# Attended product of a query stage as three float32r products, with squares summed by ScalarE

**Profile.** The page is one execution under the profiler, slowest core; times in us unless marked ns, Lnnn a source line. Parts: engine busy times, 40 slices in busy tenths (PEclk is TensorE's granted clock), DMA queues, the critical chain, the costliest instruction groups (busy, mean ns, idle before and its releaser), DMA issues.

```text
span 1393.2 us, 25852 instructions
## 1 busy us (share of the span) xinstructions
PE 1358.0 (97%) x8557; PEld 1237.9 (89%) x8558; DVE 1071.5 (77%) x2025; ACT 737.6 (53%) x1391; POOL 469.2 (34%) x435
## 2 busy tenths in 40 slices
PE   7999999999999999999999999999999989999996
PEld 6899999999999999998988778888888889999996
DVE  6788888878978977888888876777665467788785
ACT  4655766576566656765532665777632323333332
POOL 6532243224322332245168303444406312222222
PEclk9999999999999999999999999999999999999999
DMA  7423113212311321210123412000163587777783
GB/s 210 161 95 108 64 49 125 93 47 80 119 65 47 122 94 47 100 67 28 46 101 111 136 61 87 30 23 30 66 259 107 189 291 251 248 247 246 245 250 97
DMA packets 46406, 168.73 MB, mean 121 GB/s; under 512 B 7024, under 2 KB 26608, under 8 KB 37776
## 3 DMA queue, kind: packets, MB, share of 16 engines
q1 hardware_dynamic: 30048, 116.75, 23.1%
q0 software_dynamic: 16304, 51.28, 13.0%
HBM read 118.96 MB, written 41.17 MB: 115 GB/s over the span
## 4 chain that ended last, share of the span: by engine, by line
PE 92%; DVE 4%; issue 1%; ACT 1%; DMA 0%; POOL 0%; POOLq 0%; DVEq 0%; ACTq 0%
PE bank L766 26%; PE bank L768 25%; PE bank L767 25%; PE bank L969 4%; PE bank L934 2%; PE bank L1089 2%; PE bank L760 1%; PE bank L738 1%; PE bank L940 1%; DVE hTl L1595 1%; PE bank L960 1%; PE bank L704 1%; PE bank L1108 1%; PE bank L730 1%; PE bank L1036 0%
## 5 line engine op out<-in xcount | busy, mean ns | idle before, releaser
L1595 DVE TENSOR_TENSOR hTl<-hTr,hTh 128x512 fp32r<-128x512 f32 x192 | 204.7, 1090 | 62.6 <-ACT hTh L1197 62.5
L766 PE MATMUL bank<-w2h,hTh 128*128 128x256 f32 x768 | 221.5, 288 | 2.0 <-DVE hTl L1595 2.0
L547 POOL TENSOR_TENSOR ares<-an,rows_mem 128x1024 f32<-128x1024 f32 x24 | 85.1, 3546 | 395.8 <-DVE an L1563 395.8
L767 PE MATMUL bank<-w2l,hTh 128*128 128x256 f32 x768 | 217.2, 283 | 0.0
L768 PE MATMUL bank<-w2h,hTl 128*128 128x256 f32 x768 | 217.2, 283 | 0.0
L1194 ACT ACTIVATE hTr<-bank,colv 128x512 f32<-128x512 f32 x192 | 131.9, 687 | 121.4 <-PE bank L768 120.2
L766 PE MATMUL bank<-aTh,w1h 128*128 128x512 f32 x384 | 149.9, 390 | 0.0
L767 PE MATMUL bank<-aTl,w1h 128*128 128x512 f32 x384 | 149.7, 390 | 0.0
L768 PE MATMUL bank<-aTh,w1l 128*128 128x512 f32 x384 | 149.5, 389 | 0.0
L766 PEld LDWEIGHTS bank<-w2h,hTh 128*128 128x128 f32 x768 | 147.0, 191 | 2.5 <-DVE hTl L1595 2.4
L767 PEld LDWEIGHTS bank<-w2l,hTh 128*128 128x128 f32 x768 | 147.2, 192 | 0.1
(11 more groups left out here) (308 smaller groups left out, 3700.7 us busy)
## 6 DMA issues: line engine op xcount, KB each, us to landing
lo<-wg_lo SPq DMA_DIRECT2D x38, 1408.0 KB, 5.6
px<-in_wgu POOLq DMA_DIRECT2D x22, 448.0 KB, 4.8
wg_hi<-ph POOLq DMA_DIRECT2D x22, 448.0 KB, 2.9
wg_lo<-pl POOLq DMA_DIRECT2D x22, 448.0 KB, 4.3
wgh<-wg_hi SPq DMA_DIRECT2D x7, 1408.0 KB, 15.8
w1r<-in_w1T SPq DMA_DIRECT2D x6, 1024.0 KB, 4.8
w2r<-in_w2T SPq DMA_DIRECT2D x6, 1024.0 KB, 4.7
slots_x<-zero POOLq DMA_DIRECT2D x40, 130.0 KB, 4.8
```

What stands on the lines that cost most here:

```text
L547: pool.tensor_tensor(ares[b][:], an[b][:], ln1row[:, 0, ds(l * D, D)].unsqueeze(1).to_broadcast([P, GT, D]), ALU.mult)\
L766: pe.matmul(dst, wh, xh, start=first, stop=False, skip_group_check=shared)
L767: pe.matmul(dst, wh, xl, start=False, stop=False, skip_group_check=shared)
L1595: dve.tensor_tensor(part, whole, high_part, ALU.subtract).then_inc(ok, 1)
```

**Starting point.**

| what | us |
|---|---|
| time, median of 3 runs | 1391.51 (1389.14 to 1399.07) |
| profiled execution | 1394.84, span 1393.2 |
| PE busy over the span | 1358.0 (97%) |
| DVE busy over the span | 1071.5 (77%) |
| ACT busy over the span | 737.6 (53%) |
| query stage, stretch 930 to 970: PE, DVE, ACT, POOL busy of 40.00 | 40.00, 30.98, 28.76, 15.97 |
| granted clock in 930 to 970; in 1000 to 1010, the stage's end | 1.00; 0.78 |
| chain of waits, PE's share; of it `attended` (L969) | 92%; 4% |

**Task.**

```python
def _L0_attn_ref(x, Wq, Wk, Wv, Wo, bo, P):
    B, N, D, H, DH, M = (4, 1024, 256, 16, 64, 64)
    EPS = 0.0001
    def softmax_kernel(data, P, is_query):
        dn = data.shape[-1] ** (-0.25)
        ratio = P.shape[0] ** (-0.5)
        dd = jnp.einsum('bhnd,md->bhnm', dn * data, P)
        diag = (jnp.sum(data * data, axis=-1) * 0.5 * dn * dn)[..., None]
        mx = jnp.max(dd, axis=-1, keepdims=True) if is_query else jnp.max(dd)
        return ratio * (jnp.exp(dd - diag - mx) + EPS)
    b, n, _ = x.shape
    def proj(W):
        return (x @ W).reshape(b, n, H, DH).transpose(0, 2, 1, 3)
    q, k, v = (proj(Wq), proj(Wk), proj(Wv))
    qp = softmax_kernel(q, P, is_query=True)
    kp = softmax_kernel(k, P, is_query=False)
    k_cumsum = kp.sum(axis=-2)
    D_inv = 1.0 / jnp.einsum('bhnm,bhm->bhn', qp, k_cumsum)
    ctx = jnp.einsum('bhnm,bhne->bhme', kp, v)
    out = jnp.einsum('bhme,bhnm,bhn->bhne', ctx, qp, D_inv)
    out = out.transpose(0, 2, 1, 3).reshape(b, n, H * DH)
    return out @ Wo + bo
...
h = _L0_tok_ref(x, ...)                       # 6 blocks over 2048 tokens of width 256
h = h + _L0_attn_ref(_layernorm(h, axis=-1), ...)
h = h + _L0_ffn_ref(_layernorm(h, axis=-1), ...)   # shared expert and 2 of 7 routed experts
return h
```

**Patch.**

`cmat` and the turned features `qT` are held as a float32r high part (written by ScalarE's copies) and a low part (a subtraction by VectorE from the same PSUM bank), and `attended` multiplies them with `split_product`, three float32r matmuls for each f32 matmul of before. The low part of the turned features of half w-3 is made behind the maximum and exponent bias of half w-1. In three halves of four the squares are taken head by head, eight ScalarE instructions of 64 columns with an accumulator output, and VectorE's sum over them goes away. ScalarE does the exponentials ahead of the squares. The square root of the layer norm is taken for three, three and two pairs at once instead of for each pair. At the end of the stage the turn of pair 6 comes behind the first shared product. Renumbered semaphores and a moved PSUM bank for that turn are left out below.

```diff
@@ -60,6 +60,7 @@
 EPS = 1e-4
 DN = DH ** -0.25
 LG = 4
+ROOTS = ((0, 3), (3, 6), (6, 8))
 ZS = 2
 ZN = (NL - 1) * NG * ZS
 
...
@@ -145,8 +146,10 @@
         wkh = beneath(("wkh", [P, KD, HD]))
         wql = beneath(("wql", [P, KD, HD]))
         wq = sb("wq", [P, KD, HD])
+        qTl = beneath(*((f"qTl{i}", [P, 4, P]) for i in range(2)))
         wpkh = beneath(("wpkh", [P, KD, HD]))
         sb("wpkh_room", [P, KD * HD])
+        cml = beneath(("cml", [P, NP, D]))
         wv = sb("wv", [P, KD, HD])
 
         wpkl = beneath(("wpkl", [P, KD, HD]))
...
@@ -234,11 +237,11 @@
         ctxT = sb("ctxT", [P, NP, P])
         qsq = [sb(f"qsq{i}", [P, HALF]) for i in range(2)]
         kcum = sb("kcum", [P, HD])
-        cmat = sb("cmat", [P, NP, D])
+        cmh = sb("cmh", [P, NP, D], F32R)
         qe = [sb(f"qe{i}", [P, HALF]) for i in range(2)]
         ekc = sb("ekc", [P, 2 * HH])
         qp = [sb(f"qp{i}", [P, HALF]) for i in range(2)]
-        qT = [sb(f"qT{i}", [P, 4, P]) for i in range(2)]
+        qTh = [sb(f"qTh{i}", [P, 4, P], F32R) for i in range(2)]
         qs = [sb(f"qs{i}", [P, 2, HH]) for i in range(2)]
         qm = [sb(f"qm{i}", [P, HH]) for i in range(2)]
         qr = sb("qr", [P, 2, HH])
...
@@ -963,11 +966,13 @@
             def attended(i, j):
                 b, hf = j // 2 % 2, j % 2
                 pe.wait_ge(qT_ok, i * 4 + (j + 1))
+                pe.wait_ge(ql_ok, i * 4 + (j + 1))
                 if hf == 0:
                     pe.wait_ge(h2_ok, i * 2 + (j // 2 + 1))
                 for p in range(4):
-                    mm = pe.matmul(bank[6 + b][:, 0:D], qT[hf][:, p, :], cmat[:, hf * 4 + p, :],
-                                   start=(hf == 0 and p == 0), stop=(hf == 1 and p == 3))
+                    mm = split_product(bank[6 + b][:, 0:D], ((qTh[hf][:, p, :], qTl[hf][:, p, :]),
+                                                             (cmh[:, hf * 4 + p, :], cml[:, hf * 4 + p, :])),
+                                       hf == 0 and p == 0, hf == 1 and p == 3)
                 if hf == 1:
                     mm.then_inc(o_done, 1)
 
...
@@ -1009,6 +1014,7 @@
                     query(0, j)
                 if j == 2:
                     pe.wait_ge(c_ok, 4)
+                    pe.wait_ge(kc2_ok, 6)
                 if j == 3:
                     attended(0, 0)
                 if j >= 2:
...
@@ -1126,7 +1132,6 @@
             for p in (4, 5):
                 turn_r(p)
             attended(last, 3)
-            turn_r(6)
             pe.wait_ge(h2_ok, NT + 1)
             for p in (0, 1, 2):
                 logits(p)
...
@@ -1134,8 +1139,9 @@
 
             pe.wait_ge(sh_ok, 32)
             pe.wait_ge(qe_ok, 2 * NT)
-            pe.wait_ge(rT_ok, 7)
+            pe.wait_ge(rT_ok, 6)
             shared_gate(0)
+            turn_r(6)
             turn_r(7)
             for p in (3, 4):
                 logits(p)
...
@@ -1358,7 +1364,14 @@
 
             def q_square(i, j):
                 act.wait_ge(q_done, i * 4 + (j + 1))
-                act.activation(qsq[j % 2][:], bank[2 * (j % 2)][:], ACT.Square, scale=0.25).then_inc(qsq_ok, 1)
+                if j == 0:
+                    act.activation(qsq[0][:], bank[0][:], ACT.Square, scale=0.25).then_inc(qsq_ok, 1)
+                else:
+                    for h1 in range(HH):
+                        hs = slice(h1 * DH, (h1 + 1) * DH)
+                        ins = act.activation(qsq[j % 2][:, hs], bank[2 * (j % 2)][:, hs], ACT.Square, scale=0.25,
+                                             accum_out=qs[j % 2][:, 1, h1:h1 + 1])
+                    ins.then_inc(qsq_ok, 1)
 
 
             act.wait_ge(mx_step, 4)
...
@@ -1383,34 +1396,44 @@
             q_exp(0, 0)
             for k in range(4):
                 act.wait_ge(c_done, k + 1)
-                act.activation(cmat[:, 2 * k:2 * k + 2, :].rearrange("p a n -> p (a n)"), bank[cmat_bank[k]][:], ACT.Copy)\
+                act.activation(cmh[:, 2 * k:2 * k + 2, :].rearrange("p a n -> p (a n)"), bank[cmat_bank[k]][:], ACT.Copy)\
                     .then_inc(c_ok, 1)
 
 
             def q_turned(i, j):
                 act.wait_ge(tq_done, i * 4 + (j + 3))
-                act.activation(qT[j % 2][:].rearrange("p a n -> p (a n)"), bank[4 + j % 2][:], ACT.Copy).then_inc(qT_ok, 1)
-
-            def pair_root(i):
-
-                act.wait_ge(norm_step, i * 4 + (3 * NG - 1))
-                act.activation(lnsd[:, 0:2], lnm4[:, 0:4].rearrange("p (t k) -> p t k", k=2)[:, :, 1], ACT.Sqrt,
+                act.activation(qTh[j % 2][:].rearrange("p a n -> p (a n)"), bank[4 + j % 2][:], ACT.Copy).then_inc(qT_ok, 1)
+
+            def pairs_root(n):
+
+                a, b = ROOTS[n]
+                act.wait_ge(norm_step, 3 * NG + 3 * b + n)
+                act.activation(lnrs[:, 2 * a:2 * b], lnm4[:, 4 * a:4 * b].rearrange("p (t k) -> p t k", k=2)[:, :, 1], ACT.Sqrt,
                                bias=eps_t[:, 0:1]).then_inc(norm_std, 1)
 
             for j in range(4):
                 if j == 3:
                     q_turned(0, 0)
+                if j >= 2:
+                    q_exp(0, j - 1)
                 if j > 0:
                     q_square(0, j)
-                if j >= 2:
-                    q_exp(0, j - 1)
-            with act.Fori(1, NT // 2) as i:
+            def q_pair(i, n=None):
+
                 for j in range(4):
                     q_turned(i, j - 3)
-                    if j == 3:
-                        pair_root(i)
+                    q_exp(i, j - 1)
+                    if j == 3 and n is not None:
+                        pairs_root(n)
                     q_square(i, j)
-                    q_exp(i, j - 1)
+
+            with act.Fori(1, 3) as i:
+                q_pair(i)
+            q_pair(3, 0)
+            with act.Fori(4, 6) as i:
+                q_pair(i)
+            q_pair(6, 1)
+            q_pair(7)
 
             def tokens_turned(p):
                 act.wait_ge(rt_done, p + 1)
...
@@ -1437,7 +1460,6 @@
             x_high(0)
             tokens_turned(4)
             tokens_turned(5)
-            tokens_turned(6)
 
 
             def shared_silu(n):
...
@@ -1459,9 +1481,10 @@
                 r = slice(0, P) if n % FIC < FIC - 1 else slice(DH, P)
                 act.activation(hsh[n % 3][r, :], hsr[n % 3][r, :], ACT.Copy).then_inc(hsh_ok, 1)
 
-            pair_root(last + 1)
+            pairs_root(2)
             x_high(1)
             shared_silu(0)
+            tokens_turned(6)
             tokens_turned(7)
             shared_silu(1)
             shared_high(0)
...
@@ -1828,9 +1851,12 @@
                 hf = j % 2
                 src = bank[2 * hf + 1]
                 dve.wait_ge(qdd_done, i * 4 + (j + 1))
-                dve.tensor_reduce(qs[hf][:, 0, :], heads(src[:]), AX.X, ALU.max)
+                most = dve.tensor_reduce(qs[hf][:, 0, :], heads(src[:]), AX.X, ALU.max)
+                if j % 4:
+                    most.then_inc(aq_step, 1)
                 dve.wait_ge(qsq_ok, i * 4 + (j + 3))
-                dve.tensor_reduce(qs[hf][:, 1, :], heads(qsq[hf][:]), AX.X, ALU.add).then_inc(aq_step, 1)
+                if j % 4 == 0:
+                    dve.tensor_reduce(qs[hf][:, 1, :], heads(qsq[hf][:]), AX.X, ALU.add).then_inc(aq_step, 1)
                 dve.wait_ge(aq_step, i * 4 + (j + 1))
                 dve.scalar_tensor_tensor(out=qm[hf][:], in0=qs[hf][:, 0, :], scalar=-1.0, in1=qs[hf][:, 1, :], op0=ALU.mult,
                                          op1=ALU.subtract).then_inc(qm_ok, 1)
...
@@ -1876,50 +1902,79 @@
                                   hres[:, ds(i * (2 * D) + b * D, D)], ALU.add).then_inc(h2_ok, 1)
 
 
+            def turned_low(i, j):
+
+                dve.wait_ge(qT_ok, i * 4 + (j + 1))
+                dve.tensor_tensor(qTl[j % 2][:].rearrange("p a n -> p (a n)"), bank[4 + j % 2][:],
+                                  qTh[j % 2][:].rearrange("p a n -> p (a n)"), ALU.subtract).then_inc(ql_ok, 1)
+
             def pair_stats(i, b):
                 dve.wait_ge(h2_ok, i * 2 + (b + 1))
                 alone(dve)
                 dve.bn_stats(lnst[:, b, :], hres[:, ds(i * (2 * D) + (b - 2) * D, D)]).then_inc(norm_step, 1)
 
-            def pair_aggr(i):
-                dve.wait_ge(norm_step, i * 4 + (3 * NG - 2))
-                dve.wait_ge(ln2p_ok, i)
+            def pair_aggr(i, n):
+
+                dve.wait_ge(norm_step, i * 3 + (3 * NG - 1 + n))
                 alone(dve)
                 for b in range(2):
-                    ins = dve.bn_aggr(lnm4[:, 2 * b:2 * b + 2], lnst[:, b, :])
+                    ins = dve.bn_aggr(lnm4[:, ds(i * 4 + (2 * b - 4), 2)], lnst[:, b, :])
                 ins.then_inc(norm_step, 1)
 
-            def pair_apply(i):
-                dve.wait_ge(norm_std, i + NG)
-                dve.reciprocal(lnrs[:, 0:2], lnsd[:, 0:2]).then_inc(norm_step, 1)
-                dve.wait_ge(norm_step, i * 4 + 3 * NG)
-                alone(dve)
```

(75 more changed lines are left out.)

**Predicted.** TensorE was taken to bound the query stage; its saving of 9 us, less slack lost to semaphores, gave a period of 4.7 to 4.75 and 6 us gained: 1385 us, range 1377 to 1397.

**Outcome.** The kernel needs nearly the same time, 0.37% more.

The kernel after takes 1397.31 us (median of 20 runs, 1395.29 to 1406.92) against 1391.8 us for the kernel before (20 runs). The ratio is 1.0037, 95% interval 1.0022 to 1.0053: about 5 us slower, where a gain of some 6 us had been forecast. The profiled execution has a span of 1394.4 us. Single executions of one kernel differ by some microseconds, and in the six profiled executions used here the time outside the query stage runs from 1228.0 to 1236.9 us although the program is almost the same there.

What follows compares the result with a forecast made beforehand.

Steps and rivals of the forecast that it cites:

- The gain on TensorE: Query stage: three float32r products save TensorE 0.29 us per half, 9 us over 32 halves; period 4.92 could fall to 4.63.
- VectorE was called fitting: Query stage: a 0.68 us subtraction per half, reductions dropped in three of four; busy 31 becomes about 32.5 of 40 us.
- The roots were counted as a gain: Layer norm: dropping five of eight square roots saves two table loads each and TensorE waits, 1 to 2 us in all.
- the doubtful term: ScalarE per half: eight accumulating squares expected at about 0.3 us each, at least 1.74 us together; fits 4.63 up to 2.84.
- the strongest way to a slower kernel: ScalarE: each accumulating square costs 0.45 us, a half needs 5.2 us, and the kernel ends at about 1398 us.
- three subtractions: End of the query stage: they enter a serial tail at about 0.7 us each, partly paid by shorter products.

**Why the prediction was wrong.**

The kernel became slower (1397.3 against 1391.8 us, ratio 1.0037), because two things held TensorE up in the query stage, of which the prediction did not see the first and counted the second as a gain. First, VectorE's feature product collided with GpSimd's weighted product in 12 of 32 halves and then took 1.76 us instead of 0.69. Second, the batched square roots of the layer norm stalled the loop twice, for halves of 8.72 and 7.30 us beside a usual 4.80. With GpSimd's product held back until the feature product was done, the ratio to the kernel before fell from 1.0037 to 0.9995; with the roots called one half later (and ScalarE's loop around them unrolled), to 1.0003; with both, to 0.9976 (0.9951 to 1.0001).

- **The gain on TensorE was priced rightly.** The forecast was that three float32r products take 0.29 us less for each half than f32 did, and that the period could fall from 4.92 to 4.63 us. The new products have the expected pitch of 0.12 us, and with the collisions taken away the period was 4.60 us. But the kernel after ran at 4.80.
- **VectorE was called fitting, by its busy time; this step failed.** The prediction added a subtraction of 0.68 us, took away reductions of the same length and came to 32.5 us busy of 40. It was 34.94, and 32.77 with GpSimd's product held back. So the terms themselves were right; what was missing is that ScalarE, which now takes the exponentials ahead of the squares, releases GpSimd's product just when VectorE multiplies the features. The trace of before had them one behind the other (VectorE's product at 880.78 for 0.69 us, GpSimd's at 881.57). Whichever starts first keeps its time (1.29 us and 0.69), and the other pays: VectorE's takes 1.76 instead of 0.69, or GpSimd's 1.65 instead of 1.28. The Trainium skill, page "SBUF — State Buffer", section "Who interferes with whom", says that a VectorE instruction with two SBUF inputs contends with a GpSimd instruction that reads SBUF, and that the order of issue decides who blocks. The traces agree: the feature product has two SBUF inputs, while the new subtraction, with one input in PSUM, kept its 0.69 us even beside GpSimd's product, which it met in 21 of 32 halves once ScalarE took the squares first again.
- **The roots were counted as a gain; this step failed, with its sign.** The prediction counted ten table loads fewer and 1 to 2 us won. In the kernel before, VectorE took the statistics ahead of the maxima and exponent biases of its half, and the root found them ready (at 869.23, straight behind its load). The change moved them behind the features and left the root in the same half, so ScalarE waited 1.95 us with the wrong table loaded, and behind that wait stood the copy of the turned features that VectorE's new subtraction and TensorE's product need. The two long halves are (8.72 - 4.80) + (7.30 - 4.80) = 6.4 us above the usual. Not all of that is the roots': with GpSimd's product held back the same halves took 7.66 and 6.24 us, and the roots called later shortened the stage by 2.7 us alone and by 3.7 with that product held back. About 0.6 us of this is a third thing, a table load repeated at the head of ScalarE's loop: so there were nine loads fewer and not ten, and its half took 5.47 us with the load and 4.83 without. After the first stall, in which TensorE stood idle for 2.41 us, its granted clock was 0.83 in the stretch 910 to 920, and its float32r matmuls of 256 columns came every 0.21 instead of 0.12 us from 915.33 to 918.0. Only the first 0.9 us of that lie in the 8.72; the rest lengthens the half behind it.
- **ScalarE's accumulating squares were named as the doubtful term; they were not.** They were put at about 0.3 us each, at the least at what an exponential takes (1.74 us for eight), with 0.45 us as the strongest way to a slower kernel. Measured, one follows the next in 0.19 us, and eight take 1.6 us. The direction of that warning came true, its cause did not.
- **The sum.** From the first to the last feature product it took 152.5 us before and 155.3 after, over 31 periods. At the 4.63 us of TensorE's own bound it would have been 143.5, so 11.8 us are missing. With both causes taken away it took 147.5 us: the collisions and the roots account for 7.8 of the 11.8. The other 4.0 were not forecast either. They lie mostly in two groups of five halves with a mean of 5.07 us, in which VectorE writes the layer norm's rows, and in the first three halves. The end of the stage, from the last feature product to the first shared product, hardly changed (7.7 us before, 8.0 after), though three subtractions had been feared there.

That the new order of ScalarE is what brings the collision was shown by undoing it alone: with the squares first again, the steady period was 4.62 us and no feature product in it was slowed. The whole kernel took 1403.1 us, since both halves with a root then took 9.59 us.

What stays open: with both causes taken away the kernel was at 0.9976, not at the 0.994 that TensorE's gain would give. Three halves of each group of five with the mean of 5.07 us also write the normalised rows, and those rows took 1.70 instead of 0.73 us for two where they met GpSimd's product; whether moving them too would bring the rest was not tried. The timed kernels before and after differ by 5.5 us and their query stages by 3.1; the other 2.4 us were not traced to a cause.

**What to carry to other kernels.**

Where a change reorders one engine, follow what its earlier results set free: here exponentials that ended sooner started GpSimd in the same moment as a VectorE product with two SBUF inputs, and a cheaper TensorE loop turned into one that waits for VectorE. A batch of rare work (table loads, roots) is worth its count only if its input is ready when its turn comes; here one half later was late enough. Busy shares (32.5 of 40) do not show either; the start times of the two engines beside each other do.

**What the runs showed of the hardware.**

- A ScalarE activation of 64 columns with an accumulator output appears as two records, ACTIVATE and ACTIVATION_READ_ACCUMULATOR (0.27 and 0.26 us), but the two overlap with their neighbours: the pitch was 0.19 us, less than the 0.22 us of an exponential of 64 columns with a bias from SBUF (eight in 1.74 us).
- The collision of VectorE and GpSimd alternated in the software pipeline: in the steady stretch every second half collided with VectorE as the loser (1.76 us) and in the halves between GpSimd was the loser (1.65 us), with distances of 5.58, 4.12, 5.19 and 4.31 us in turn between feature products where 4.60 was possible.
- It is not only products of two full SBUF tensors that collide: the normalised rows, VectorE instructions with one SBUF tensor of 128x256 and two values per partition, took 1.70 instead of 0.73 us for two beside GpSimd's product.
- A table load inside a hardware loop of ScalarE was repeated at the head of the loop in its second round, 1.28 us at 932.77, although no function that needed another table had run since the load at 912.57. The Trainium skill, page "ScalarE: Activation LUTs", section "What ACT_TABLE_LOAD costs", gives about 1283 ns for the load itself, which every load in these traces shows.
